# Opening loads of a four-layer graph kernel divided anew between two DMA queues

**Profile.** How to read it: one execution, slowest core, us unless ns; L and a number is a source line. 1 busy time by engine, 2 the same in 40 slices (tenths; PEclk the granted TensorE clock), 3 DMA queues, 4 the chain that set the end, 5 groups by cost and what they waited for, 6 DMA issues and landing times.

```text
span 1291.8 us, 26291 instructions
## 1 busy us (share of the span) xinstructions
PE 1243.9 (96%) x8278; PEld 1026.0 (79%) x8278; DVE 982.3 (76%) x3896; ACT 1018.5 (79%) x2785; POOL 921.7 (71%) x1870
## 2 busy tenths in 40 slices
PE   6899999999999999999999999999999999999987
PEld 5677888787888888888888888888888887787775
DVE  2477787877877788888777878777888877787774
ACT  2588888887888888888888888888888888878842
POOL 4576777777787777778777877877877678676631
PEclk8999999999999999999999999999999999999999
DMA  6001111101111101111110011110011120000000
GB/s 207 2 26 34 34 42 34 30 21 42 42 42 42 34 18 33 42 42 42 42 42 20 23 42 42 42 42 26 10 33 42 33 67 20 23 26 18 18 33 25
DMA packets 43579, 47.84 MB, mean 37 GB/s; under 512 B 11184, under 2 KB 38960, under 8 KB 43440
## 3 DMA queue, kind: packets, MB, share of 16 engines
q1 hardware_dynamic: 41856, 44.44, 11.8%
q10 hardware_dynamic: 1584, 1.71, 0.5%
HBM read 37.62 MB, written 8.52 MB: 36 GB/s over the span
## 4 chain that ended last, share of the span: by engine, by line
PE 66%; ACT 11%; DVE 10%; POOL 9%; issue 2%; SPq 1%; DMA 1%; DVEq 0%; POOLq 0%
PE ps L545 11%; PE ps L557 9%; PE ps L607 8%; PE ps L564 7%; PE ps L649 7%; PE ps L661 5%; PE ps L670 4%; PE ps L620 4%; ACT z L773 4%; PE ps L585 3%; DVE z L843 3%; PE ps L636 3%; POOL val L496 2%; PE ps L599 2%; ACT z L697 2%; POOL z L474 2%
## 5 line engine op out<-in xcount | busy, mean ns | idle before, releaser
L474 POOL TENSOR_SCALAR z<-z,rec 128x256 f32<-128x256 f32 x768 | 362.5, 492 | 142.6 <-DVE rec L920 127.7
L773 ACT ACTIVATE z<-z,neg_max 128x256 f32<-128x256 f32 x512 | 253.9, 501 | 31.1 <-DVE neg_max L909 30.8
L545 PE MATMUL ps<-ident,z 128*128 128x128 f32 x1792 | 237.5, 274 | 8.8 <-POOL z L519 5.4
L545 PEld LDWEIGHTS ps<-ident,z 128*128 128x128 f32 x1792 | 204.2, 141 | 34.6 <-issue 10.0
L909 DVE CUSTOM_DVE_ANT_0 z<-ps,mask_n 128x256 f32<-128x256 f32 x512 | 185.3, 418 | 41.7 <-PE ps L620 37.3
L697 ACT ACTIVATE z<-z,cols 128x256 f32<-128x256 f32 x320 | 137.8, 499 | 23.4 <-DVE neg_max L850 23.2
L843 DVE CUSTOM_DVE_ANT_0 z<-pT,mask_t 128x256 f32<-128x256 f32 x256 | 147.9, 635 | 1.4 <-DMA pT<-passing 1.4
L761 ACT ACTIVATE pT<-ps 128x1024 f32<-128x1024 f32 x128 | 129.7, 1017 | 23.0 <-PE ps L636 12.1
L519 POOL TENSOR_SCALAR z<-z,neg_max 128x256 f32<-128x256 f32 x128 | 65.4, 521 | 89.8 <-ACT z L697 89.6
L564 PE MATMUL ps<-val,pT 128*128 128x259 f32 x512 | 124.8, 388 | 3.2 <-ACT pT L790 2.9
L767 ACT ACTIVATE z<-z,neg_max 128x256 f32<-128x256 f32 x256 | 126.7, 500 | 0.3
(11 more groups left out here) (87 smaller groups left out, 2606.4 us busy)
## 6 DMA issues: line engine op xcount, KB each, us to landing
pT<-passing SPq DMA_DIRECT2D x32, 512.0 KB, 4.4
x_in<-in_x SPq DMA_DIRECT2D x32, 256.0 KB, 5.1
qkT<-in_adj SPq DMA_DIRECT2D x32, 256.0 KB, 2.7
out<-x_run SPq DMA_DIRECT2D x32, 256.0 KB, 4.0
w_sb<-in_L_gnn_W SPq DMA_DIRECT2D x3, 256.0 KB, 8.0
w_sb<-in_L_gnn_W SPq DMA_DIRECT2D x1, 512.0 KB, 7.7
passing<-cols SPq DMA_DIRECT2D x32, 4.0 KB, 2.0
pT<-in_L_gnn_a ACTq DMA_DIRECT2D x2, 128.0 KB, 4.9
```

Of the source, the lines that this page charges most:

```text
L474: made = op.tensor_scalar(z[s][:, h % 4, t, :], z[s][:, h % 4, t, :], factor(h, t), 0.0, ALU.mult, ALU.add)
L545: done = tr(halves(b)[:, m, t * P:(t + 1) * P], z[s][:, h % 4, t, m * P:(m + 1) * P], ident[:])
L773: made = fn(z[s][:, h % 4, t, :], z[s][:, h % 4, t, :], ACT.Exp, scale=-1.0, bias=neg_max1[s][:, h, t:t + 1], accum_out=sum1[s][:, h, t:t ...
```

**Timings so far.**

| | before |
|---|---|
| median of 3 runs | 1290.49 us (1289.52 to 1290.63) |
| the profiled execution's own time | 1293.55 us |
| its span in the trace | 1291.8 us |
| TensorE matmul busy | 1243.9 us (96%) |
| ScalarE, VectorE, GpSimd busy | 1018.5, 982.3, 921.7 us |
| granted TensorE clock, mean | 0.992 |
| TensorE matmul busy in 0 to 40 us, by 5 us | 2.89, 5.00, 2.88, 2.77, 3.71, 3.38, 2.59, 4.22 us |
| granted clock in the same stretches | 1.00, 1.00, 0.89, 0.76, 0.66, 1.00, 0.60, 0.72 |
| GB/s moved in the same stretches | 110, 344, 251, 322, 291, 19, 2, 2 |

**Computes.**

```python
h = relu(layernorm(x)); x = x + L0(h, W, a, adj)          # one head, leaky scores s_i + s_j
h = relu(layernorm(x)); x = x + L1(h, adj, Wq, Wk, Wv, Wo) # eight heads of 32, q.k scores
h = relu(layernorm(x)); x = x + L2(adj, h, W1, ..., W2, ...)  # two GAT layers, 4 heads, then 1
h = relu(layernorm(x)); x = x + L3(h, adj, w_src, w_dst, b)   # one head on h itself

def L0(h, W, a, adj):
    Wh = h @ W
    e = leaky((Wh @ a1)[:, :, None] + (Wh @ a2)[:, None, :])
    attention = softmax(where(adj > 0, e, -9e15), axis=1)
    return leaky(einsum('bij,bjf->bif', attention, Wh))
```

**Patch.** SyncE starts features and masks of all five slots first (before: of graphs 0 and 1, then weights, then the others), and after them the inputs of layer 2 and the row vectors. ScalarE starts the weights of layers 0 and 1 (w0, a0, wq, wk, wv, wo). The places of the weight loads in SyncE's plan are removed; the order of all other steps is the same. Spare transposes: four are added ahead of `hT0` of graph 1, and those ahead of `ou0` of graph 1 go from 9 to 15.

```diff
         SPARE_TURNS = {
-            ("hT0", 0): 50, ("ou0", 1): 9, ("hT1", 0): 9, ("tz0", 0): 9, ("tz1", 0): 3, ...
+            ("hT0", 0): 50, ("hT0", 1): 4, ("ou0", 1): 15, ("hT1", 0): 9, ("tz0", 0): 9, ("tz1", 0): 3, ...
...
-        ONCE = ("col0", "col1", "col2", "lwv", "lwo", "lw1", "lw2")
+        ONCE = ("col0", "col1", "col2")
...
-                if g == 0 if name in ONCE else g >= 2 or name not in ("xi", "aj"):
+                if g == 0 if name in ONCE else g >= len(SLOTS) or name not in ("xi", "aj"):
...
 SyncE:
-            load_x(0)
-            load_adj(0)
-            weight(w0_sb[:, :, 0:D], w0, w0_in)
-            load_x(1)
-            load_adj(1)
-            weight(wq_sb[:], wq, qk_in)
-            weight(wk_sb[:], wk, qk_in)
+            for g in SLOTS:
+                load_x(g)
+                load_adj(g)
+            on_all(att1_bc[:, 0], att_src1, w1_in)
+            on_all(att1_bc[:, 1], att_dst1, w1_in)
+            for half in range(2):
+                weight(w1_sb[:, :, half, 0:D], w1[:, half * D:(half + 1) * D], w1_in)
+            on_all(att2_bc[:, 0, :], att_src2[0], w2_in)
+            on_all(att2_bc[:, 1, :], att_dst2[0], w2_in)
+            weight(w2_sb[:, :, 0:D], w2, w2_in)
+            for dst, src in ((b1_bc[:], b1), (b2_bc[:], b2), (w3_bc[:, 0, :], w_dst3), (w3_bc[:, 1, :], w_src3),
+                             (b3_bc[:], b3)):
+                on_all(dst, src, rows_in)
...
-                if name == "lwv":
-                    weight(wv_sb[:], wv, v_in)
-                elif name == "lwo":
-                    weight(wo_sb[:], wo, o_in)
-                elif name == "lw1": ...
-                elif name == "lw2": ...
...
 ScalarE:
+            weight(w0_sb[:, :, 0:D], w0, w0_in)
             for half in range(2):
                 engine.dma_start(a0_bc[:, half, :],
                                  a0[half * D:(half + 1) * D, 0].partition_broadcast(P)).then_inc(w0_in, 16)
-            (att1, att2, b1, b2, w3, b3: now on SyncE)
+            weight(wq_sb[:], wq, qk_in)
+            weight(wk_sb[:], wk, qk_in)
+            weight(wv_sb[:], wv, v_in)
+            weight(wo_sb[:], wo, o_in)
```

More of the change, by code:

```diff
@@ L277, in four_graph_layers @@
                 1699.14, 1699.14, 1746.76, 1747.82, 1756.83, 1786.46, 1798.72, 1739.82, 1974.4, 1999.89, 2027.34,
[1 row of a table removed]
[1 row of a table added]
         }
         SPARE_TURNS = {
-            ("hT0", 0): 50, ("ou0", 1): 9, ("hT1", 0): 9, ("tz0", 0): 9, ("tz1", 0): 3, ("tz2b", 29): 4,
-            ("ou3", 29): 3, ("pj3", 30): 15, ("tz2_0", 31): 6, ("tz3b", 30): 5, ("rw4", 31): 28, ("tz3b", 31): 9,
+            ("hT0", 0): 50, ("hT0", 1): 4, ("ou0", 1): 15, ("hT1", 0): 9, ("tz0", 0): 9, ("tz1", 0): 3,
+            ("tz2b", 29): 4, ("ou3", 29): 3, ("pj3", 30): 15, ("tz2_0", 31): 6, ("tz3b", 30): 5, ("rw4", 31): 28,
+            ("tz3b", 31): 9,
         }
@@ L391, in weight, with on_all @@
                 sp.dma_start(dst, src.rearrange("(c p) n -> p c n", p=P)).then_inc(semaphore, 16)
-            load_x(0)
-            load_adj(0)
-            weight(w0_sb[:, :, 0:D], w0, w0_in)
-            load_x(1)
-            load_adj(1)
-            weight(wq_sb[:], wq, qk_in)
-            weight(wk_sb[:], wk, qk_in)
+            def on_all(dst, src, semaphore):
+                sp.dma_start(dst, src.partition_broadcast(P)).then_inc(semaphore, 16)
+            for g in SLOTS:
[11 more added lines that the diff above has]
+                on_all(dst, src, rows_in)
             for name, g in turns("SP"):
                 s = g % len(SLOTS)
-                if name == "lwv":
-                    weight(wv_sb[:], wv, v_in)
-                elif name == "lwo":
-                    weight(wo_sb[:], wo, o_in)
[L407 to L412, removed]
+                if name == "aj":
                     load_adj(g)
@@ L699, in leaky, with weight @@
                 return made
+            def weight(dst, src, semaphore):
+                engine.dma_start(dst, src.rearrange("(c p) n -> p c n", p=P)).then_inc(semaphore, 16)
+            weight(w0_sb[:, :, 0:D], w0, w0_in)
             for half in range(2):
```

**After the run.** The kernel now needs 0.62% less time.

| | before | after |
|---|---|---|
| median | 1290.49 us | 1281.84 us |
| lowest to highest | 1289.52 to 1291.75 (5 runs) | 1279.86 to 1284.87 (5 runs) |
| the profiled execution's own time | 1293.55 us | 1280.23 us |
| its span | 1291.8 us | 1278.5 us |
| granted TensorE clock, mean | 0.992 | 0.998 |

The ratio is 0.9938, 95% interval 0.9924 to 0.9952: faster by 8.0 us of 1290.49 (6.2 to 9.8); the medians themselves lie 8.65 us apart. So from here on the traces are compared place by place, and the timed ratio carries the verdict.

The account below looks back on a forecast made before the run. The prediction took TensorE to bound the whole kernel (busy 96%), but waits on loads and small steps the first 40 us. It summed 4.6 + 0.6 = 5.2 us saved, giving 1285.3 us, range 1282.3 to 1289.0.

Parts of the forecast that it names:

- Graph 2's features land by 13, graph 0's scores start near 17.1: Opening, VectorE: with features first, graph 2's land by about 13 us; graph 0's layer 0 scores begin 4.2 us earlier.
- Graph 1's scores start 4.6 us earlier: Opening, graph 1's layer 0 scores: mask step up to 2.4 us earlier, and the 2.18 us wait for graph 3's features gone.
- A higher clock may give up to 1.8 us, I count 0.6: Graph 1's product on TensorE: 3.75 us against graph 0's 1.97, so a higher clock may save up to 1.8; 0.6 counted.
- Helped by six more spare transposes: Gap before graph 1's product: a shorter gap with six more spare transposes inside helps the higher clock; no separate size.
- The ten spare transposes lie in idle time: Opening, TensorE: the ten added spare transposes fall where the engine idles; no time was counted for them.
- Carried unshortened to the end: From the opening to the kernel's end: the whole 5.2 us is kept, because every later step follows from these.
- Weights on the second queue may take bandwidth from graph 0: Strongest opposite case: graph 0's features slowed, first steps 3 us later, lower clock eats the rest, 1293 us; slower: chance 0.03.

**Why the prediction was right in its direction and mechanism, and short in its size.**

**The main cause.** In the kernel before, three opening loads came late: the features of graphs 2 and 3 and the mask of graph 1. Two short steps of VectorE stood ahead of work that was ready: the statistics of graph 2 ahead of graph 0's layer 0 scores, those of graph 3 ahead of graph 1's. The features of graph 2 were queued behind five weight loads and those of graph 3, the last load of SyncE's opening, behind eight, so VectorE sat still until 20.34 and again until 26.88 us. The change starts features and masks first; the scores began at 16.50 and 21.41 instead of 21.26 and 27.78, the first attention scores of layer 1 at 35.62 instead of 43.71, and the kernel became faster by 8.0 us (6.2 to 9.8). Four runs bear this out. The new order of loads with the old spare transposes gave a ratio of 0.9929 to the kernel before (the changed kernel: 0.9938), the whole gain. With the features and masks of graphs 2 to 4 started last in the changed kernel, behind the weights of layer 2 and the row vectors, it was 1.0003, all of the gain gone. With the order of the new loads but without the division between two engines it was 0.9949. With only VectorE's order changed and all loads as before, so that neither step blocks the scores, it was 0.9968, about half of the gain; there the chain that ended last runs through the late mask of graph 1 (used at 14.26 instead of 11.47 us) and its projection at a low clock. No run moved the mask alone.

**"Graph 2's features land by 13, graph 0's scores start near 17.1": held.** 12.97 and 16.50.

**"Graph 1's scores start 4.6 us earlier": too small.** They started 6.37 us earlier. The forecast took 2.4 us from the mask of graph 1 and 2.2 us from graph 3's features. The mask step itself began 3.10 us earlier (11.47 instead of 14.57), of which 2.57 us arrived at the start of graph 1's projection. Then came 1.68 us because the projection took 2.01 us instead of 3.69 us, which the sum left out, and 2.12 us from graph 3's features.

**"A higher clock may give up to 1.8 us, I count 0.6": the step that failed.** The product of graph 1 took 1.97 us instead of 3.75 us, and from graph 1's scores to layer 1 it was 14.21 instead of 15.93 us, 1.72 us less. With the projection that is 3.4 us where 0.6 was counted; 2.57 + 1.68 + 2.12 + 1.72 = 8.09 us, as measured at layer 1, against a forecast sum of 5.2. In the kernel before the projection took its 3.69 us at a granted clock of 0.66 (20 to 25 us) and the product its 3.75 us at 0.60 (30 to 35 us); the forecast used only the second.

**"Helped by six more spare transposes": wrong.** The new loads with the old transposes gave 0.9929 with the clock at 1.00; the new transposes with the old loads gave 0.9994. By the Trainium skill, TensorE: Matmul & The Clock Gate, Part 1, the clock has two states, low by default and after idleness, full after sustained work; the traces agree, with 0.50 after an idle stretch of 7.76 us in one run. That shorter gaps held the clock up fits the rows but is not shown: TensorE idled the same 2.12 us ahead of graph 0's projection in both kernels, and that projection took 2.73 us before and 1.98 us after.

**"The ten spare transposes lie in idle time": not all.** The four ahead of graph 1's first transposes are on the chain that ended last, with 0.45 us. Without the ten, TensorE turned to graph 1's transposes 0.66 us earlier and layer 1 began 0.59 us earlier (35.03 instead of 35.62), each in one trace.

**But the clock brought nothing measurable by itself.** With the old loads and more spare transposes, the projection of graph 1 took 2.01 us and ended 3.3 us earlier, and the kernel took 1289.46 us beside 1288.79: ScalarE's copy of it stood behind graph 0's softmax, and that behind the late load. The slow projection had hidden in the same wait. The fast product of graph 1 (1.92 us in that run) is less clear: layer 1 began 1.09 us earlier in its trace, and the ratio of 1.0007 (0.9998 to 1.0017) shows none of it. The terms of the sum are therefore not additive: the projection's share of the clock can be had only when the waits are gone. Moving the two steps of VectorE alone, with the mask late and the clock low, brought 2.82 us at layer 1 and 4.1 us (2.7 to 5.5) by the ratio.

**"Carried unshortened to the end": held.** 8.09 us at layer 1, 8.49 us at the first store, 7.45 us at the thirteenth, 8.0 us by the timed ratio.

**"Weights on the second queue may take bandwidth from graph 0": did not happen.** Its statistics began at 4.20 us instead of 6.23. That lead was not used, as the 50 spare transposes held TensorE until 10.5 us.

**The division between the engines** is a small part. Without it 6.83 of the 8.09 us at layer 1 remained; the rest was the mask of graph 1, at 13.27 instead of 11.47 us. The page DMA: Bandwidth & Descriptors of the Trainium skill, section Issuing engines are not separate DMA queues, says that loads started by several engines share the same 16 DMA engines, and only the time to issue is saved; the traces agree, with 358 GB/s at most in a 5 us stretch with the division and 349 GB/s without.

**What to carry to other kernels.**

Where engines run in a fixed order, a load's deadline is set not by its own consumer's importance but by what stands behind that consumer: sort opening loads by the first instruction in any engine's order that waits for them, and look in the timeline for an engine with 0.00 us busy while the others have finished what it needs. Two repairs exist, an earlier load or a later step; moving two short steps brought half the gain (4.1 of 8.0 us) without touching a load. When a wait is removed, also count each matmul group behind it that runs below full clock in the same stretch, and before repairing only the clock, check that nothing else, such as a copy queued behind a late step, holds back the result of the slow group.

**What the runs showed of the hardware.**

- The time from starting a load of 256 KB to its landing grew with what was in flight: the features of graph 0, first on an empty queue, were there 3.4 us after their start (0.79 to 4.20); with features last, those of graph 2, started at 13.14, took 10.44 us. In the three stretches of 5 us from 10 to 25 us of that run the DMA engines moved 360, 232 and 273 GB/s.
- Starting a load took SyncE 0.43 us at first and over 2 us once several were under way (the fourth load of features in the kernel after: 2.16 us; the load of wo with all large loads on SyncE: 2.66 us), so that in the kernel after its last load was not started before 18.78 us. This did no harm: VectorE began to work on the weights of layer 2 at 48.20 us.
- The clock's fall is not told by the gap alone. Behind the same 2.12 us of idle TensorE, the projection of graph 0 took 1.98 us in the kernel after, in the same kernel with the old transposes and in the one with all large loads on SyncE. It took 2.45 to 3.46 us in the kernel before, with VectorE's order changed, with features last, and with the new transposes and old loads. These are single traces, and what decided is open.
- Open: in the pair of profiled executions the distance grew from 8 to 11 us in the second half of the kernel. No run was made on that, and the times of the changed kernel differ by up to 5 us from one execution to another.
- Not tried: fewer than 50 spare transposes at the start. In the kernel after GpSimd had graph 0's normalised values ready at 7.98 us, and TensorE turned to them at 10.51.
